# Second attention: rotary query rows made in two halves of 512 tokens, on another schedule

## What was changed

The rotary rows of the next group are made in two halves of 512 tokens, each with its own exchange, rotation, high part and low part. The order of the four lifts becomes raw 0, latent 0, latent 1, raw 1, and their steps 0, 3, 5, 7 (before: raw 0, raw 1, latent 0, latent 1 in steps 0, 2, 4, 6). VectorE's latent low parts go from steps 5 and 7 to 4 and 6. GpSimd rotates half 0 in steps 2, 3, 4 and half 1 in steps 9, 10, 11 (before: all in 4 to 9). ScalarE's rotary high part of half 0 is written in step 6 and VectorE's low part in step 7, each as two operations of 64x512; those of half 1 are written in steps 1 and 2 of the group that uses them. TensorE waits for half 0 at step 0 and for half 1 at step 8. Ahead of the first group VectorE still does all six rotations, and then the low part of half 0 alone.

```diff
+        LIFTS = (("raw", 0), ("lat", 0), ("lat", 1), ("raw", 1))
...
-                r = PE_ROWS[hd]
-                e.wait_ge(roped, g * 6 + 6)
-                e.activation(q[u][hd][0][r, :], raw[r, :], ACT.Copy).then_inc(qhi, 1)
+        def rope_act(e, g, u, half):
+
+            t = columns(half)
+            e.wait_ge(roped, g * 6 + 3 * half + 3)
+            for hd in range(2):
                 r = PE_ROWS[hd]
+                e.activation(q[u][hd][0][r, t], raw[r, t], ACT.Copy).then_inc(qhi, 1)
...
+        def rope_dve(e, g, u, half):
+
+            t = columns(half)
+            e.wait_ge(qhi, g * 8 + 2 * half + 6)
+            for hd in range(2):
                 r = PE_ROWS[hd]
-                e.wait_ge(qhi, g * 6 + 5 + hd)
-                e.tensor_tensor(q[u][hd][1][r, :], raw[r, :], q[u][hd][0][r, :].bitcast(F32),
+                e.tensor_tensor(q[u][hd][1][r, t], raw[r, t], q[u][hd][0][r, t].bitcast(F32),
                                 ALU.subtract).then_inc(qlo, 1)
...
-        AT_PE = {0: 0, 2: 1, 4: 2, 6: 3}
-        AT_ACT = {0: 0, 2: 1, 4: 2, 6: 3, 12: 4, 13: 5}
-        AT_DVE = {5: 2, 7: 3, 13: 4, 14: 5}
-        AT_POOL = {4: 0, 5: 1, 6: 2, 7: 3, 8: 4, 9: 5}
+        AT_PE = {0: 0, 3: 1, 5: 2, 7: 3}
+        ROPE_ACT, ROPE_DVE = 6, 7
+        REST_ACT, REST_DVE = 1, 2
+        LAT_DVE = {4: 1, 6: 2}
+        AT_POOL = {2: 0, 3: 1, 4: 2, 9: 3, 10: 4, 11: 5}
...
-                def exchange(g):
-
-                    e.wait_ge(raw_out, (g + 1) * 2)
+                def exchange(g, half):
+
+                    t = columns(half)
+                    e.wait_ge(raw_out, 2 * g + half + 1)
                     for r in range(0, P, 64):
-                        e.dma_start(swap[r:r + 32, :], raw[r + 32:r + 64, :]).then_inc(swapped, 16)
-                        e.dma_start(swap[r + 32:r + 64, :], raw[r:r + 32, :]).then_inc(swapped, 16)
+                        e.dma_start(swap[r:r + 32, t], raw[r + 32:r + 64, t]).then_inc(swapped[half], 16)
+                        e.dma_start(swap[r + 32:r + 64, t], raw[r:r + 32, t]).then_inc(swapped[half], 16)
...
                     if t < core.SI and t % PREP == 0:
-                        g = t // PREP
-                        e.wait_ge(qhi, (n * 2 + g + 1) * 6)
-                        e.wait_ge(qlo, (n * 2 + g + 1) * 6)
+                        g = n * 2 + t // PREP
+                        e.wait_ge(qhi, g * 8 + 6)
+                        e.wait_ge(qlo, g * 8 + 6)
+                    if t < core.SI and t % PREP == PREP // 2:
+                        g = n * 2 + t // PREP
+                        e.wait_ge(qhi, g * 8 + 8)
+                        e.wait_ge(qlo, g * 8 + 8)
...
-                for k in (2, 3):
-                    prep_dve(e, 0, 0, k)
+                for k in (1, 2):
+                    lat_dve(e, 0, 0, k)
                 e.wait_ge(tables, 32)
                 for k in range(6):
                     rotate(e, 0, k)
-                for k in (4, 5):
-                    prep_dve(e, 0, 0, k)
+                rope_dve(e, 0, 0, 0)
...
+                    rest = this_pair(n, t, REST_DVE)
+                    if rest:
+                        rope_dve(e, *rest)
...
-                for k in range(6):
-                    prep_act(e, 0, 0, k, False)
+                raw_act(e, 0, 0, 0)
+                raw_act(e, 0, 0, 3)
+                lat_act(e, 0, 0, 1)
+                lat_act(e, 0, 0, 2)
+                rope_act(e, 0, 0, 0)
```

More of the change, by code:

```diff
@@ L1726, in attend1 @@
         raw_out = ph.sem("raw_out")
-        swapped = ph.sem("swapped")
+        swapped = [ph.sem("swapped0"), ph.sem("swapped1")]
         roped = ph.sem("roped")
@@ L1738, in place, with columns @@
             return C.banks[k % 4] if isinstance(g, int) and g == 0 else C.prep
+        LIFTS = (("raw", 0), ("lat", 0), ("lat", 1), ("raw", 1))
+        def columns(half):
+            return slice(half * HALF, (half + 1) * HALF)
         def prep_pe(e, g, u, k, later):
+            kind, half = LIFTS[k]
             if k == 0:
                 e.wait_ge(wf_in[u], wf_count(g, u))
[L1744 to L1755, removed]
+            if later and k == 0:
+                e.wait_ge(raw_out, g * 2)
+            if later and k == 1:
+                e.wait_ge(raw_out, g * 2 + 1)
+            if later and k >= 2:
+                e.wait_ge(qhi, g * 8 + 2 * (k - 1))
+                e.wait_ge(qlo, g * 8 + 2 * (k - 1))
+            m = slice(P, 2 * P) if kind == "raw" else slice(0, P)
+            t = columns(half)
             accumulate(e, place(g, k)[:, :], [
@@ L1784, in prep_dve, with raw_act @@
[L1784 to L1794, removed]
+        def raw_act(e, g, u, k):
+            half = LIFTS[k][1]
+            e.wait_ge(lifted, g * 4 + k + 1)
+            if g:
+                e.wait_ge(qhi, (g - 1) * 8 + 6 + 2 * half)
+                e.wait_ge(qlo, (g - 1) * 8 + 6 + 2 * half)
+            e.activation(raw[:, columns(half)], place(g, k)[:, :], ACT.Copy).then_inc(raw_out, 1)
@@ new lines, in lat_act @@
+        def lat_act(e, g, u, k):
+            t = columns(LIFTS[k][1])
+            e.wait_ge(lifted, g * 4 + k + 1)
+            for hd in range(2):
+                r = LAT_ROWS[hd]
+                e.activation(q[u][hd][0][r, t], place(g, k)[r, :], ACT.Copy).then_inc(qhi, 1)
+        def rope_act(e, g, u, half):
+            t = columns(half)
+            e.wait_ge(roped, g * 6 + 3 * half + 3)
+            for hd in range(2):
+                r = PE_ROWS[hd]
+                e.activation(q[u][hd][0][r, t], raw[r, t], ACT.Copy).then_inc(qhi, 1)
@@ new lines, in lat_dve @@
+        def lat_dve(e, g, u, k):
+            half = LIFTS[k][1]
+            t = columns(half)
+            e.wait_ge(qhi, g * 8 + 2 * half + 2)
+            for hd in range(2):
+                r = LAT_ROWS[hd]
+                e.tensor_tensor(q[u][hd][1][r, t], place(g, k)[r, :], q[u][hd][0][r, t].bitcast(F32),
+                                ALU.subtract).then_inc(qlo, 1)
+        def rope_dve(e, g, u, half):
+            t = columns(half)
+            e.wait_ge(qhi, g * 8 + 2 * half + 6)
+            for hd in range(2):
@@ L1795, in prep_dve @@
                 r = PE_ROWS[hd]
-                e.wait_ge(qhi, g * 6 + 5 + hd)
-                e.tensor_tensor(q[u][hd][1][r, :], raw[r, :], q[u][hd][0][r, :].bitcast(F32),
+                e.tensor_tensor(q[u][hd][1][r, t], raw[r, t], q[u][hd][0][r, t].bitcast(F32),
                                 ALU.subtract).then_inc(qlo, 1)
         def rotate(e, g, k):
-            t = slice((k % 2) * HALF, (k % 2 + 1) * HALF)
-            if k < 2:
-                e.wait_ge(swapped, (g + 1) * 64)
+            half, part = k // 3, k % 3
@@ L1805, in rotate @@
+            t = columns(half)
+            if part == 0:
+                e.wait_ge(swapped[half], (g + 1) * 64)
                 e.tensor_tensor(swap[:, t], swap[:, t], st[:, t], ALU.mult).then_inc(roped, 1)
-            elif k < 4:
-                e.wait_ge(raw_out, g * 2 + 2)
+            elif part == 1:
+                e.wait_ge(raw_out, g * 2 + half + 1)
                 e.tensor_tensor(raw[:, t], raw[:, t], ct[:, t], ALU.mult).then_inc(roped, 1)
@@ L1824, in next_pair, with this_pair @@
             return n * 2 + g + 1, (g + 1) % 2, at[t % PREP]
+        def this_pair(n, t, at):
+            if t >= core.SI or t % PREP != at:
+                return None
+            g = t // PREP
+            return n * 2 + g, g % 2, 1
         with nc.Block() as block:
@@ L1848, in _ @@
                 e.dma_start(st[:, :], rows_sin).then_inc(tables, 16)
-                exchange(0)
+                exchange(0, 0)
+                exchange(0, 1)
                 load(1, 1, 0)
-                exchange(1)
+                exchange(1, 0)
+                exchange(1, 1)
                 for n in range(1, NG1 // 2):
                     load(n * 2, 0, 1)
-                    exchange(n * 2)
+                    exchange(n * 2, 0)
+                    exchange(n * 2, 1)
                     load(n * 2 + 1, 1, 1)
                     store(n * 2 - 2, 0)
-                    exchange(n * 2 + 1)
+                    exchange(n * 2 + 1, 0)
+                    exchange(n * 2 + 1, 1)
                     store(n * 2 - 1, 1)
@@ L1892, in slot @@
                     softmax_dve(e, C, s, n, t, later)
-                    nxt = next_pair(n, t, last, AT_DVE)
+                    nxt = next_pair(n, t, last, LAT_DVE)
                     if nxt:
-                        prep_dve(e, *nxt)
-                for k in (2, 3):
-                    prep_dve(e, 0, 0, k)
+                        lat_dve(e, *nxt)
+                    nxt = next_pair(n, t, last, {ROPE_DVE: 0})
+                    if nxt:
+                        rope_dve(e, *nxt)
+                    rest = this_pair(n, t, REST_DVE)
[3 more added lines that the diff above has]
+                    lat_dve(e, 0, 0, k)
                 e.wait_ge(tables, 32)
@@ L1914, in slot @@
```

(14 more changed lines are left out.)

## The program it belongs to

```
q = rmsnorm(hidden_states @ wq_a.T, q_a_ln_w) @ wq_b.T
q_nope, q_pe = (q[..., :NOPE], q[..., NOPE:])          # 128 and 64 wide
q_pe = apply_rope(q_pe, cos, sin)                      # x * cos + rot * sin, rot swaps halves of 32
q_abs = einsum('bhsd,hdc->bhsc', q_nope, q_absorb)     # to the 64 latent columns
scores = (einsum('bhsc,btc->bhst', q_abs, kv) + einsum('bhsd,bxtd->bhst', q_pe, k_pe)) * SCALE
attn = softmax(where(causal, scores, min))
x = einsum('bhst,btc->bhsc', attn, kv)
```

## Where the time went without the edit

| | before |
|---|---|
| time, median of 3 runs (lowest, highest) | 1603.19 us (1593.45, 1609.17) |
| profiled execution: time, span | 1605.04 us, 1603.5 us |
| mean granted TensorE clock | 0.874 |
| busy: PE, DVE, ACT, POOL | 1262.6, 895.1, 734.5, 520.2 us |
| attention 2, first batch (757 to 1032 us), PE busy in 850 to 900 us | 47.90 of 50 us, clock 1.00 |
| PE idle before the transposes L781 until the DVE evacuation L717, whole span | 31.8 us, 34 times |
| PE idle before the scores L766 until the DVE low part L1797 | 21.4 us, 2 times |

### One profiled run, no edit

One profiled execution on the slowest core, in us unless ns is written; L12 is line 12 of the kernel. 1 busy time (PEld: TensorE's weight loads), 2 busy tenths in 40 slices (PEclk: granted clock), 3 DMA queues, 4 the chain that ended last, 5 costly groups with the idle time before them and its releaser, 6 DMA issues. The chain is left out here.

```text
span 1603.5 us, 22609 instructions
## 1 busy us (share of the span) xinstructions
PE 1262.6 (79%) x7428; PEld 893.8 (56%) x7428; DVE 895.1 (56%) x2331; ACT 734.5 (46%) x1668; POOL 520.2 (32%) x556
## 2 busy tenths in 40 slices
PE   2675729888888838677699999997575999999977
PEld 1564714433333317466576666765564677777656
DVE  6656538766666533343666666661243666666640
ACT  1544403555454620452566666650153666666640
POOL 0221233333233110040355555530050555555520
PEclk8797955888777968788899999998797999999998
DMA  2213187554453049301111111005102111111005
GB/s 78 109 60 123 56 99 64 55 59 58 51 59 37 22 153 269 112 2 63 47 37 37 37 37 37 27 14 158 49 1 85 25 39 38 39 39 39 18 28 157
DMA packets 133157, 101.02 MB, mean 63 GB/s; under 512 B 48240, under 2 KB 120368, under 8 KB 132784
## 3 DMA queue, kind: packets, MB, share of 16 engines
q1 hardware_dynamic: 132000, 98.53, 27.4%
q10 hardware_dynamic: 1040, 1.05, 0.2%
HBM read 56.30 MB, written 34.87 MB: 57 GB/s over the span
## 5 line engine op out<-in xcount | busy, mean ns | idle before, releaser
L748 POOL TENSOR_SCALAR a_p<-a_p,a_rl 128x128 f32<-128x128 f32 (+7 forms) x256 | 215.6, 842 | 400.1 <-DVE a_rl L690 400.1
L731 ACT ACTIVATE a_p<-psum,a_nm 128x128 f32<-128x128 f32 (+7 forms) x256 | 189.5, 740 | 107.5 <-DVE a_nm L684 106.9
L1225 ACT ACTIVATE a_pt<-psum 128x512 f32<-128x512 f32 (+3 forms) x384 | 166.9, 492 | 154.3 <-PE psum L1098 152.8
L1088 PE MATMUL psum<-a_op_k,a_op_q 64*128 64x512 f32 (+3 forms) x384 | 162.6, 510 | 52.9 <-POOL a_op_k L1023 32.1
L781 PE MATMUL psum<-ident,a_p 128*128 128x128 f32 x1152 | 170.1, 275 | 31.8 <-DVE a_pt L717 31.8
L803 PE MATMUL psum<-a_pt,v 128*64 128x256 f32 (+1 forms) x1280 | 158.9, 370 | 1.1 <-ACT a_ot L817 1.1
L781 PEld LDWEIGHTS psum<-ident,a_p 128*128 128x128 f32 x1152 | 129.6, 140 | 53.5 <-issue 48.3
L684 DVE CUSTOM_DVE_ANT_0 psum<-psum,mask_a 128x128 f32<-128x128 f32 (+3 forms) x128 | 63.8, 499 | 149.4 <-PE psum L766 149.3
L1098 PE MATMUL psum<-a_op_q,a_op_k 64*128 64x512 f32 (+3 forms) x384 | 134.7, 455 | 0.0
L715 ACT ACTIVATE a_pt<-psum 128x256 f32<-128x256 f32 (+2 forms) x192 | 87.4, 455 | 94.8 <-PE psum L781 93.8
L1088 PEld LDWEIGHTS psum<-a_op_k,a_op_q 64*128 64x128 f32 x384 | 79.6, 235 | 90.3 <-issue 32.3
(11 more groups left out here) (257 smaller groups left out, 2810.7 us busy)
## 6 DMA issues: line engine op xcount, KB each, us to landing
a_swap<-a_raw SPq DMA_DIRECT2D x64, 128.0 KB, 2.3
ot_d<-a_ot SPq DMA_DIRECT2D x16, 512.0 KB, 2.6
o_ot<-ot_d SPq DMA_DIRECT2D x16, 512.0 KB, 6.2
a_raw_q<-qk_d SPq DMA_DIRECT2D x48, 128.0 KB, 5.1
a_raw_k<-qk_d SPq DMA_DIRECT2D x48, 128.0 KB, 9.5
a_wf<-wf_d SPq DMA_DIRECT2D x16, 384.0 KB, 3.2
qk_d<-p_stage_h SPq DMA_DIRECT2D x8, 512.0 KB, 2.7
qk_d<-p_stage_l SPq DMA_DIRECT2D x8, 512.0 KB, 3.4
```

The lines of the kernel that those rows point to most:

```text
L731: e.activation(s.p[:, t % NPB, 0:(i + 1) * P], C.score[t % 2][:, 0:(i + 1) * P], ACT.Exp, scale=-1.0, bias=s.nm[:, k:k + 1], accum_out=s.l ...
L748: e.tensor_scalar(s.p[:, t % NPB, 0:(i + 1) * P], s.p[:, t % NPB, 0:(i + 1) * P], s.rl[:, k:k + 1], 1.0, ALU.mult, ALU.mult).then_inc(s.no ...
L1088: e.matmul(bank_a("score", g, k)[:, 0:k1 - k0], q[rows(hd), hd % 2, i * P:(i + 1) * P], kk[rows(hd), hd % 2, k0:k1], start=True, stop=True ...
L1225: e.activation(pt[:, k // G0 % NPT, hd, off:HALF], bank_b("score", g, k)[:, off:HALF], ACT.Exp, scale=-1.0).then_inc(exped, 1)
```

## Timing with the edit

Run time went up by 0.88%.

The change made the kernel slower. Its median is 1618.40 us (11 runs, 1610.75 to 1626.09) against 1604.61 us for the kernel before (11 runs); the ratio is 1.0088 with a 95% interval of 1.0057 to 1.0119. The profiled execution after spans 1615.8 us.

The account below looks back on a forecast made before the run. TensorE was taken as the limit, busy 47.90 of 50 us, idling mostly before transposes that wait for VectorE's evacuation. Terms -10 + 8 + 0 gave -2 us, so 1601 us, between 1585 and 1614.

Parts of the forecast that it names:

- the freed steps 13 and 14: Taking the 64x1024 low parts (VectorE, 1.22 us each) out ends TensorE's 0.64 us wait per group: 16 x 0.64 = 10 us gained.
- the 31.8 us of the table: TensorE's idle time before transposes; two waits per group, 0.64 and 1.29 us, over 16 groups were said to make 30.9.
- the second wait: TensorE's 1.29 us wait per group was to stay, since VectorE's reduction had itself waited 0.27 us for TensorE's scores.
- the low part in step 2: 1.4 us on VectorE ahead of the evacuation: new TensorE wait of 0.4 to 0.7 us, 15 times, 6 to 10 us lost.
- The first group: At the batch's start, where scores waited 10.70 us, saving and loss were to cancel: 0.
- the 3.5 us: Saving from the halved low part at the batch's start, offset by ScalarE waiting for the fourth lift and VectorE's six rotations.
- The lifts' new steps: Steps 4 and 6 lose TensorE lifts and gain 1.4 us on VectorE; no term in the sum, only a feared slower case.
- the way to 1617 us: Strongest slower case: a 1 us wait per group in steps 4 and 6 too; slower by over 1% had chance 0.20.
- everything else: The sum's third term, 0, given for the batch's start; the sum was -10 + 8 + 0.

## Looking back

### Why the prediction was wrong

The prediction was 1601 us, between 1585 and 1614, with about equal chances for both directions; the kernel took 1618.4 us, 13.8 us more than before. The main cause is the second half of the rotary query rows, whose high parts stand on ScalarE in step 1 and whose low parts on VectorE in step 2 of the group that uses them. With these pieces left out of groups 1 to 7, and made ahead of the first step for the first, the kernel took 1598.84 us, and each batch, from its first scores to its last exponential, 303.7 us instead of 313.1: 18.8 us in both. The prediction had priced them at 8 us. That kernel does less work than the one before, so its 303.7 us against 306.0 are not a gain that the change could have kept; and in the medians it is a ratio of 0.9978 with an interval up to 1.0010.

- **What the freed steps 13 and 14 give.** The prediction read two waits of TensorE for VectorE's copies in each group, 0.64 and 1.29 us, and said that only the first goes: 16 x 0.64 = 10 us. The mechanism held: the first went, the second became 1.39 us, and steps 12 to 14 shortened by 0.82 us, in 14 groups 11.5 us. That the number is close is luck in part. The wait of 0.64 us stands in 14 groups and not in 16, since the last group of a batch makes no queries for a next one; the 31.8 us of the table, which 16 pairs of waits seemed to fill, have 4.8 us of other waits in them, at the two batches' ends (0.19, 1.68 and 0.55 us each). That the second wait stays was read from one bracket: VectorE's reduction ahead of that copy had itself waited for TensorE's scores, so the low part before it delayed nothing.
- **What the low part in step 2 costs.** The prediction laid 1.4 us ahead of the copy at step 3 and got a new wait of 0.4 to 0.7 us, 6 to 10 us in all. The mechanism is the one seen: the wait is 0.74 us. The size was too small: step 2 lengthens by 0.93 us (3.48 against 2.55 us without the pieces), in the 14 later groups 13.0 us. For one thing, a bracket is less than the delay. Where TensorE does not wait, the transposes start 0.12 us after the last scores, whose modelled duration is 0.28 us; where it waits 0.74 us, they start 1.03 us after them, 0.91 us later. For another, ScalarE's high parts of 2 x 0.63 us in step 1 had no term of their own, and VectorE's low parts waited 0.52 us for them. Moved alone to step 13 of the group before they took the wait down to 0.41 us and step 2 to 3.15 us.
- **The first group: the step that failed.** The prediction counted only the waiting time before the first scores, where it saw no gain, and then took the first group at the middle group's price for step 2. The wait before the first scores did change little (10.70 us became 10.2, and 17.6 us from the first lift to the first scores became 17.0), but the 3.5 us that it credits to the halved low part have no row behind them: the low parts ahead of the first scores went from 2.44 to 1.37 us. And the first group has no transposes or values of a group before it. Its steps 1 to 3 last 0.5 to 1.5 us each before the change, and are a chain of scores, minimum and exponential; the pieces put between them on ScalarE and VectorE lengthen it. It grew by 3.9 us a batch. Making the second half ahead of the first step, for that group alone, took 2.8 us a batch off again (313.1 to 310.3). Of these 2.8 us, about 1.2 are a stretch of 3.4 us in which TensorE's clock was granted at 0.50, after a stretch in which it was busy for 3.74 of 6.4 us; the kernel before has no such stretch there.
- **The lifts' new steps.** The prediction put them at nothing and feared, as the way to 1617 us, a wait of 1 us a group in steps 4 and 6. There is one of 0.24 us in step 5, and without the second half's pieces the middle group keeps 0.26 us of loss beside the gain in steps 12 to 14 (39.23 = 39.79 - 0.82 + 0.26). So 1617 us, near as it is to the 1618.4, is not what happened. That a lift covers VectorE's copies was shown by putting the lifts back into steps 2, 4 and 6: steps 2 and 3 fell from 6.66 to 6.05 us, but another low part then stood uncovered, and a batch took 313.4 us.

In sum, for both batches, predicted against measured: steps 12 to 14, 10 against 11.5 us gained; the second half in steps 1 and 2, 8 against 18.8 us lost, of which about 13 in the later groups and 5.7 in the first groups; everything else, 0 against 6.8 us lost, worked out as what is missing to 14.1 us, the difference of the traces. Of the 6.8 us, 3.1 are the lifts' steps in the middle groups (0.26 x 12). The remainder lies in the first group. TensorE's waits at the lifts grew there from 1.4 to 2.5 us a batch: in the new order two lifts and not one come behind a latent lift, and wait until its low part has been written. No run took this apart.

### What to carry to other kernels

Before work is moved from a full step of a pipeline to a light one, ask why the light one is light: in the short steps of this kernel the engines that look idle are links of a chain, and 1.4 us on VectorE and 1.3 us on ScalarE cost 0.93 us a group there, while the steps they left gave back 0.82. Cost the first pass through a pipeline by itself, since the overlapping work of the pass before is missing; here it held 3.9 of 7.1 us. And compare traces by the start of one operation of each step, not by the list of waits alone: the waits of TensorE in front of transposes and values grew by 6 us, all its waits by 11, the steps by 14.

### What the runs showed of the hardware

An elementwise operation on VectorE with both inputs in SBUF can be held up by GpSimd. The low part of 64x512 takes 0.68 us; where a GpSimd operation had begun before it, it took 0.96 us with 0.42 us of overlap, and 1.49 us with 0.96 us of overlap (the second half's two low parts put into step 14). The latent low parts, of the same size but with one input in PSUM, took 0.66 to 0.70 us with and without a GpSimd operation beside them. Timed the other way, in that same step 14, GpSimd's row of 1024 took 1.51 us instead of 1.13 when it began 0.17 us into the first low part, and the first low part kept its 0.69 us. The one that starts first is not slowed. In the kernel before, the low part as one operation of 64x1024 took 1.20 to 1.22 us each time, and it was GpSimd that paid: its rows of 896 and 1024, begun 0.2 to 0.3 us into it, took 1.9 us instead of 1.0 and 1.1, off the path. With two of 64x512 in that step 14 in its place, GpSimd's row came out longer by 0.38 us and the second low part by 0.81 us, and the pair took 2.2 us. The Trainium skill, page "SBUF — State Buffer", section "Who interferes with whom", says that "A DVE instruction with two SBUF inputs contends with a GpSimd instruction that reads SBUF", that the shared port pair is an exclusive lock, and that the order of issue decides who blocks. These durations agree with it.

What makes TensorE's clock fall in the first group is not settled by these runs. In the changed kernel it fell to 0.50 after TensorE had been busy for 3.74 of 6.4 us. With the lifts back in steps 0, 2, 4 and 6 TensorE was busy for 3.95 of 6.4 us in the same steps, little more, and the clock stayed at 1.00.

```profile
775.40:781.80 6.40, 3.95 (x19) 3.03 (x18) 4.15 (x12) 4.25 (x13) 3.02 (x6) 1.00 0.17 44
```
